# The first operands of a fused attention kernel: loaded as float32 on the sync queue and cast on VectorE and ScalarE

**Profiler page.** The page is one execution under the profiler, slowest core; times in us unless marked ns, Lnnn a source line. Parts: engine busy times, 40 slices in busy tenths (PEclk is TensorE's granted clock), DMA queues, the critical chain, the costliest instruction groups (busy, mean ns, idle before and its releaser), DMA issues.

```text
span 647.9 us, 18765 instructions; the slowest of 8 cores (640.1 to 647.9 us)
## 1 busy us (share of the span) xinstructions
PE 595.8 (92%) x6656; PEld 337.0 (52%) x6656; DVE 369.5 (57%) x794; ACT 523.4 (81%) x590; POOL 29.8 (5%) x50
## 2 busy tenths in 40 slices
PE   2699999999999999999999999899998998999943
PEld 0356555666555556665567555455554554555521
DVE  0246455655688886225562565854484447668474
ACT  0245899999999999999877789899998998899710
POOL 4000100000000000000000000110000100110000
PEclk9799999999999999999999999999998999899986
DMA  7999900111231110011200000142012400442324
GB/s 126 173 220 336 222 29 8 34 34 37 51 80 34 38 33 17 3 14 22 51 3 1 2 3 3 33 76 91 35 48 53 99 34 34 99 99 68 100 65 130
DMA packets 12472, 42.66 MB, mean 66 GB/s; under 512 B 1760, under 2 KB 1888, under 8 KB 11488
## 3 DMA queue, kind: packets, MB, share of 16 engines
q0 software_dynamic: 6480, 27.27, 21.4%
q1 hardware_dynamic: 5904, 14.20, 6.3%
HBM read 43.56 MB, written 8.39 MB: 80 GB/s over the span
## 4 chain that ended last, share of the span: by engine, by line
PE 75%; DVE 7%; ACT 6%; issue 6%; DMA 5%; DVEq 0%; POOL 0%; ACTq 0%; POOLq 0%; SPq 0%
PE ps_sc L511 19%; PE ps_j L465 19%; PE ps_pv L540 17%; PE ps_j L475 9%; PE ps_j L494 8%; ACT PT L570 6%; PE ps_sc L523 3%; DMA bv_s<-bvrep 2%; DMA wq<-wqg 2%; DVE on_s L680 1%; PE ps_j L485 1%; DVE bn L717 1%; DMA xr<-bfrep 1%; DVE bn L718 1%; DVE zf L641 0%
## 5 line engine op out<-in xcount | busy, mean ns | idle before, releaser
L570 ACT ACTIVATE PT<-ps_sc 128x1024 bf16<-128x1024 f32 x512 | 501.0, 1024 | 59.8 <-PE ps_sc L511 42.4
L540 PEld LDWEIGHTS ps_pv<-va,PT 128*128 128x128 bf16 x4096 | 186.9, 98 | 78.2 <-issue 12.5
L540 PE MATMUL ps_pv<-va,PT 128*128 128x65 bf16 x4096 | 204.4, 194 | 5.3 <-DVE on_s L680 3.7
L511 PE MATMUL ps_sc<-qT,kT 64*128 64x512 bf16 x896 | 175.6, 388 | 7.5 <-DVE qT L665 3.3
L465 PE MATMUL ps_j<-xT,wk 128*128 128x512 bf16 x256 | 78.3, 397 | 15.0 <-DMA xT<-xTc 12.8
L494 PE MATMUL ps_j<-wfq,yqT 128*128 128x512 bf16 x256 | 76.2, 402 | 6.9 <-DVE zf L641 5.6
L465 PE MATMUL ps_j<-xT,wq 128*128 128x512 bf16 x256 | 80.9, 389 | 0.0
L475 PE MATMUL ps_j<-wv,xT 128*128 128x256 bf16 x512 | 77.5, 282 | 0.0
L511 PEld LDWEIGHTS ps_sc<-qT,kT 64*128 64x128 bf16 x896 | 44.1, 93 | 40.5 <-issue 19.0
L626 DVE TENSOR_TENSOR va<-ps_j,bv_s 128x512 bf16<-128x512 f32 x32 | 22.1, 693 | 68.2 <-PE ps_j L475 42.0
L475 PEld LDWEIGHTS ps_j<-wv,xT 128*128 128x128 bf16 x512 | 42.7, 100 | 29.3 <-issue 24.4
(11 more groups left out here) (55 smaller groups left out, 308.3 us busy)
## 6 DMA issues: line engine op xcount, KB each, us to landing
xr<-x POOLq DMA_DIRECT2D x4, 2048.0 KB, 54.9
xr<-bfrep POOLq DMA_DIRECT2D x16, 512.0 KB, 5.2
out<-zf SPq DMA_DIRECT2D x16, 512.0 KB, 2.7
wst<-wfh SPq DMA_DIRECT2D x16, 256.0 KB, 2.6
xT<-xTc POOLq DMA_DIRECT2D x3, 1024.0 KB, 30.5
wk<-wkg POOLq DMA_DIRECT2D x8, 256.0 KB, 4.7
wq<-wqg POOLq DMA_DIRECT2D x8, 256.0 KB, 8.9
wv<-wvg POOLq DMA_DIRECT2D x4, 512.0 KB, 8.6
```

Of the source, the lines that this page charges most:

```text
L511: i = e.matmul(ps_sc[:, n % 2, half * 512:(half + 1) * 512], kT[r0:r0 + 64, g % 2, hp, kt * 128:(kt + 1) * 128], qT[r0:r0 + 64, q_block(2 ...
L540: i = e.matmul(ps_pv[:, half, t * 65:t * 65 + 65], PT[:, n % 4, half * 512 + t * 128:half * 512 + (t + 1) * 128], va[:, g % 2, kt, h * 65: ...
L570: e.activation(PT[:, n % 4, :], ps_sc[:, n % 2, :], AF.Exp, bias=SHIFT, scale=0.125).then_inc(exp_done, 1)
```

**Old kernel.**

| | us |
|---|---|
| median of 3 runs | 647.8 (647.04 to 647.93) |
| the profiled execution, its time | 649.48 |
| its span on the slowest core, core 6 | 647.9 |
| spans of its eight cores | 640.1 to 647.9 |
| busy on core 6: TensorE, weight loads, VectorE, ScalarE, GpSimd | 595.8, 337.0, 369.5, 523.4, 29.8 |

**Reference program.**

```python
xq = rope(x @ wq_w.T + wq_b); xk = rope(x @ wk_w.T + wk_b); xv = x @ wv_w.T + wv_b   # (2048, 1024)
scores = einsum('bqhd,bkhd->bhqk', xq, xk) / sqrt(64)
attn = softmax(scores)                                   # over the 2048 keys
y = layernorm(x + einsum('bhqk,bkhd->bqhd', attn, xv))
yq, wq8 = fp8_e4m3(y), fp8_e4m3(ffn_weight)
out = layernorm(y + yq @ wq8.T + ffn_bias)
```

**Change tried.** The first K weights (`wk[:, 0]`), the first Q weights (`wq[:, 0]`) and quarter 0 of x are loaded as float32 into three staging tiles, by plain loads at the head of the sync queue: K weights, x in four pieces of two 128-row chunks, with the Q weights ahead of the last piece. VectorE casts the K weights and chunks 0, 1, 4, 5 and 6 of x to bf16, ScalarE chunks 2 and 3, the Q weights, and chunk 7. The staging tiles lie in the last 24 KB (per partition) of `xr`, whose last two quarters are loaded only after the casts. GpSimd sets V's ones column first, and issues `wv` and what follows when the last piece of x has landed. The sync queue's loads of the first rotation table and the first quarter of V's bias no longer wait for a weight. TensorE no longer waits for the ones column at its start, but ahead of the first P times V.

```diff
--- before.py
+++ after.py
@@ -291,6 +291,10 @@
     lnv = sb("lnv", (128, 8))
     rstd = sb("rstd", (128, 8))
     xr = sb("xr", (128, NT, D))
+
+    x0_f = sb("x0_f", (128, NC, 512), offset=top[0] - 4 * 4096)
+    wk_f = sb("wk_f", (128, NC, 128), offset=top[0] - 5 * 4096)
+    wq_f = sb("wq_f", (128, NC, 128), offset=top[0] - 6 * 4096)
     xT_at = top[0]
     xT = sb("xT", (128, 4, NC, 512), BF16)
     kT = sb("kT", (128, 2, 2, S), BF16)
@@ -335,7 +339,8 @@
         ld_tab = [sem("ld_tab%d" % c) for c in range(4)]
         ld_wk = [sem("ld_wk%d" % c) for c in range(2)]
         ld_wq = [sem("ld_wq%d" % c) for c in range(4)]
-        ld_x0 = [sem("ld_x0_%d" % k) for k in range(2)]
+        ld_x0 = [sem("ld_x0_%d" % k) for k in range(4)]
+        ld_wkf, ld_wqf, cast_dve, cast_act = map(sem, ("ld_wkf", "ld_wqf", "cast_dve", "cast_act"))
         ld_x = [sem("ld_x%d" % c) for c in range(4)]
         ld_xr = [sem("ld_xr%d" % c) for c in range(4)]
         ld_wf = [sem("ld_wf%d" % c) for c in range(2)]
@@ -367,13 +372,29 @@
             elif BEFORE[j] is not None:
                 evicted(e, BEFORE[j])
 
+        def first_operands(e, cc):
+
+            if cc == 0:
+                e.wait_ge(cast_dve, 2)
+            elif cc == 2:
+                e.wait_ge(cast_act, 1)
+            elif cc == 4:
+                e.wait_ge(cast_dve, 3)
+            elif cc == 6:
+                e.wait_ge(cast_dve, 4)
+            elif cc == 7:
+                e.wait_ge(cast_act, 3)
+
         @block.sync
         def _(e):
+            e.dma_start(out=wk_f[:], in_=wk_h[0]).then_inc(ld_wkf, 16)
+            for k in range(4):
+                e.dma_start(out=x0_f[:, 2 * k:2 * k + 2], in_=xt_h[0, :, 2 * k:2 * k + 2]).then_inc(ld_x0[k], 16)
+                if k == 2:
+                    e.dma_start(out=wq_f[:], in_=wq_h[0]).then_inc(ld_wqf, 16)
             e.dma_start(out=bk_s[:], in_=bk_h).then_inc(ld_bias, 16)
             e.dma_start(out=bq_s[:], in_=bq_h).then_inc(ld_bias, 16)
-            e.wait_ge(ld_wk[0], 16)
             e.dma_start(out=tab[:, 0], in_=tab_h[:, 0]).then_inc(ld_tab[0], 16)
-            e.wait_ge(ld_wq[0], 16)
             e.dma_start(out=bv_s[:, 0:256], in_=bv_h[:, 0:256]).then_inc(ld_bv0, 16)
             e.wait_ge(ld_wq[1], 16)
             e.dma_start(out=tab[:, 1], in_=tab_h[:, 1]).then_inc(ld_tab[1], 16)
@@ -403,17 +424,17 @@
 
         @block.gpsimd
         def _(e):
-            e.dma_start(out=wk[:, 0], in_=wk_h[0]).then_inc(ld_wk[0], 16)
-            for k in range(2):
-                e.dma_start(out=xT[:, 0, 4 * k:4 * k + 4], in_=xt_h[0, :, 4 * k:4 * k + 4]).then_inc(ld_x0[k], 16)
-            e.dma_start(out=wq[:, 0], in_=wq_h[0]).then_inc(ld_wq[0], 16)
+            e.memset(va.ap().rearrange("p b t (h d) -> p (b t h) d", d=65)[:, :, 64:65], 1.0).then_inc(ones_ok, 1)
+            e.wait_ge(ld_x0[3], 16)
             e.dma_start(out=wv[:], in_=wv_h[0]).then_inc(ld_wv, 16)
             e.dma_start(out=wk[:, 1], in_=wk_h[1]).then_inc(ld_wk[1], 16)
             e.dma_start(out=wq[:, 1], in_=wq_h[1]).then_inc(ld_wq[1], 16)
-            e.memset(va.ap().rearrange("p b t (h d) -> p (b t h) d", d=65)[:, :, 64:65], 1.0).then_inc(ones_ok, 1)
             for c in range(1, 4):
                 e.dma_start(out=xT[:, c], in_=xt_h[c]).then_inc(ld_x[c], 16)
             for c in range(4):
+                if c == 2:
+                    e.wait_ge(cast_dve, 4)
+                    e.wait_ge(cast_act, 3)
                 e.dma_start(out=xr[:, 4 * c:4 * c + 4, :], in_=x_h[c]).then_inc(ld_xr[c], 16)
 
             def load_k(p):
@@ -441,8 +462,6 @@
 
         @block.tensor
         def _(e):
-            e.wait_ge(ones_ok, 1)
-
             def job_part(j, lo, hi):
                 job = JOBS[j]
                 kind, total = job[0], MMS[job[0]]
@@ -453,15 +472,17 @@
                     _, p, c = job
                     w = wk[:, p % 2] if kind == "K" else wq[:, p % 4]
                     if lo == 0:
-                        if kind == "K":
-                            e.wait_ge(ld_wk[p % 2], 16 * (p // 2 + 1))
-                        else:
-                            e.wait_ge(ld_wq[p % 4], 16 * (p // 4 + 1))
+                        if p and kind == "K":
+                            e.wait_ge(ld_wk[p % 2], 16 * (p // 2 + p % 2))
+                        elif p:
+                            e.wait_ge(ld_wq[p % 4], 16 * (p // 4 + (p % 4 > 0)))
                         if c:
                             e.wait_ge(ld_x[c], 16)
                     for cc in range(lo, hi):
-                        if j == 0 and cc % 4 == 0:
-                            e.wait_ge(ld_x0[cc // 4], 16)
+                        if j == 0:
+                            first_operands(e, cc)
+                        elif j == 1 and cc == 0:
+                            e.wait_ge(cast_act, 2)
                         i = e.matmul(ps, w[:, cc, :], xT[:, c, cc, :],
                                      start=(cc == 0), stop=(cc == NC - 1))
                 elif kind == "V":
@@ -527,6 +548,8 @@
                 i.then_inc(sc_done, 1)
 
             def pv(n):
+                if n == 0:
+                    e.wait_ge(ones_ok, 1)
                 b, kt = n // NT, n % NT
                 g, qc, hp = block_of(b)
                 e.wait_ge(exp_done, n + 1)
@@ -562,6 +585,12 @@
 
             e.wait_ge(warm_ok, 1)
             e.activation(lnv[:, 0:1], lnv[:, 0:1], AF.Exp, bias=0.0, scale=1.0)
+            e.wait_ge(ld_x0[1], 16)
+            e.activation(xT[:, 0, 2:4, :], x0_f[:, 2:4, :], AF.Copy, bias=0.0, scale=1.0).then_inc(cast_act, 1)
+            e.wait_ge(ld_wqf, 16)
+            e.activation(wq[:, 0], wq_f[:], AF.Copy, bias=0.0, scale=1.0).then_inc(cast_act, 1)
+            e.wait_ge(ld_x0[3], 16)
+            e.activation(xT[:, 0, 7, :], x0_f[:, 7, :], AF.Copy, bias=0.0, scale=1.0).then_inc(cast_act, 1)
             for n in range(-1, NEND):
                 if 0 <= n < NSTEP:
                     e.wait_ge(sc_done, n + 1)
@@ -600,6 +629,14 @@
         @block.vector
         def _(e):
             e.memset(lnv[:, 0:1], 0.0).then_inc(warm_ok, 1)
+            e.wait_ge(ld_wkf, 16)
+            e.tensor_copy(wk[:, 0], wk_f[:]).then_inc(cast_dve, 1)
+            e.wait_ge(ld_x0[0], 16)
+            e.tensor_copy(xT[:, 0, 0:2, :], x0_f[:, 0:2, :]).then_inc(cast_dve, 1)
+            e.wait_ge(ld_x0[2], 16)
+            e.tensor_copy(xT[:, 0, 4:6, :], x0_f[:, 4:6, :]).then_inc(cast_dve, 1)
+            e.wait_ge(ld_x0[3], 16)
+            e.tensor_copy(xT[:, 0, 6, :], x0_f[:, 6, :]).then_inc(cast_dve, 1)
 
             def evac(j):
                 job = JOBS[j]
```

**Outcome.** About level: a run takes 0.46% more time than it did.

The changed kernel took 650.6 us (median of 14 runs) beside 647.0 us of the kernel before on the same chips: the ratio is 1.0046, with a 95% interval of 1.0032 to 1.006. The change is slower by about 3.0 us, where 4.3 us less had been forecast.

A forecast was written before the change was run, and what follows sets the result against it. The prediction took TensorE to be held at the start by x's late landing and V's bias, and fully busy from 45 us. Gains of 3 + 1.9 - 0.6 = 4.3 us gave 643.5 us, between 641.0 and 646.6.

The forecast's parts named there:

- the third term: GpSimd's queue at the start: wv issued after x's last piece, up to 1 us lost, 0.6 in the sum.
- the first term: Start of the kernel: first operands land earlier by float32 loads, first scores 2.5 to 3 us earlier, 3 in the sum.
- From 45 us on TensorE is fully busy, so what the start gains reaches the end whole: From 45 us on: TensorE fully busy at the full clock, so the start's gain should reach the end whole.
- wv, issued after that landing, comes about when V wants it: V's weights at the start: wv lands at 19 to 20.5 us, about when V wants it; up to 1 us lost.
- The last piece lands at 12.2 to 13.6 us, the first scores come near 19.5: Sync queue's head: 3.1 MB at 295 to 340 GB/s from about 3 us; first scores 2.5 to 3 us earlier.
- strongest way to the other side: Start: float32 loads no faster, wv at 23.5, longer low clock; 3 us lost, 1.9 back, 649.3 us; slower given 0.06.
- V's bias is there, and 1.9 us of TensorE's wait go: Eviction of the first two V jobs: the bias has landed by then, so TensorE's 1.9 us wait goes.
- The low clock before 31 us: Stretch from 22.2 to 31.3 us, granted clock 0.66: moves along with the work, giving little either way.

The follow-up runs named there:

- the hold alone: Kernel before, with GpSimd waiting for the second half of x's first quarter before issuing wv, V's ones column still set behind wv: 650.7 us, ratio 1.0051.

**Why the prediction was wrong.**

**The main cause of the 3.0 us is the second rotation table, a load that the change doesn't touch.** The sync queue issues it when the second Q weights have landed, and these come after `wv` and the second K weights on GpSimd's queue. The change holds that queue until the last piece of x has landed (the hold). On four of the eight cores the table went out at 27.7 to 28.4 us, where it had gone out at 23.5 to 24.2, and landed near 42. VectorE waited 3.7 to 5.0 us for it, TensorE 2.1 to 3.9 us behind that, and then ran a K job in the low clock (3.30 instead of 1.90 us on the slowest core). With the table's wait taken out of the changed kernel, the kernel took 646.9 us (0.9988 of the kernel before, instead of 1.0046). With the table issued later in the old kernel (by 6.4 us in the mean of the cores) and nothing else done, it took 652.7 us (1.0094).

**Two terms of the sum failed.** The forecast was 3 us for earlier first operands, 1.9 for V's bias, less 0.6 for the hold: 4.3 us gained, where 3.0 were lost. Of these 7.3 us the table's late issue makes 3.8: it belongs to the third term. The other 3.5 are missing even with the table let go, when the gain was 0.8 us; the first term accounts for them by the traces, since its gain of 3 us did not come.

**"From 45 us on TensorE is fully busy, so what the start gains reaches the end whole": right as far as it goes.** What stood at the scores of step 12, near 65 us (1.8 us later in the mean, 2.6 us on the latest core) is about what stood at the end (3.0 us). But between the first scores and 45 us lay loads that had arrived just in time. I looked for the waits that the trace showed, and a load with little slack shows no wait. Its issue time did show: 23.48 us on the slowest core before, a landing about 13 us later, near 37 by estimate from the 12.6 to 14.7 us that it took on the cores that waited for it, and its first use at 40.0; on core 7 the old kernel already waited 0.36 us for it, 12.6 us after its issue at 23.25. The first use on the slowest core, then on core 7, both in the old kernel:

```profile
40.01 0.42 DVE L651 TENSOR_TENSOR t<-raw,tab_s 128x512 bf16<-128x512 bf16 x1
```

```profile
35.82 0.43 DVE L651 TENSOR_TENSOR t<-raw,tab_s 128x512 bf16<-128x512 bf16 x1 [0.36 <-DMA tab_s<-tab]
```

By these numbers a start 4 us earlier would have run into that table even had the first operands come as forecast; no run shows it.

**"wv, issued after that landing, comes about when V wants it", so the hold costs up to 1 us: the step that failed.** `wv` itself was in time, though only since the first scores were late too: it landed 7.9 us after its issue on the slowest core, where 6.6 had been reckoned, and V's first job, behind scores at 24.30, waited 0.18 us for it. I costed the hold by the one load right behind it. The loads behind that one (the second weights, the second quarter of x, for which a K job waited 1.00 us) and the loads of the other queue chained to their landing were not followed to their users. That term was 0.6 us in the sum; measured, the four cores that end last lose 5.2 us against the old kernel between the scores of step 2 (near 32 us) and step 5 (near 48 us), and letting the table alone go gives 3.8 us of kernel time back. Put into the old kernel alone, behind V's ones column, the hold gave 1.0014 of the time before, with V's bias landing early on seven cores; the bias let go alone gave 0.9975: there the hold cost 0.39%, 2.5 us.

**"The last piece lands at 12.2 to 13.6 us, the first scores come near 19.5": wrong.** It landed at 16.6 us on the slowest core and at 14.5 to 16.6 on the eight (15.7 in the mean), and the first scores came at 23.4 in the mean of the cores, 1.1 us later than before instead of about 2.8 earlier. In the old kernel the same three things (K weights, x's quarter, Q weights, 3.1 MB of float32) had all landed at 15.7 to 16.8 us (16.2 in the mean) through the casting loads. So the float32 loads brought these bytes in half a microsecond earlier in the mean and not 3. I had divided 3.1 MB by a rate taken from long stretches (295 to 340 GB/s). The changed kernel wrote at 212 GB/s over the first 16.5 us, and nothing before 2 us. The order took back more than that half: the K job's last matmuls now wait for all 3.1 MB and a cast, where they waited for 2.6 MB before, so they start at 17.20 us on the slowest core instead of 14.65. That this is what makes the first scores later is read from the traces; no run had another order. The forecast's strongest way to the other side had a late landing (at 14.5) and gave 649.3 us, but for `wv` and the clock, not for the table; its own terms, 3 us lost and 1.9 given back on 647.8, make 648.9.

**"V's bias is there, and 1.9 us of TensorE's wait go": right.** From the first to the third scores took 10.0 us before and 7.8 after, in the mean of the cores. With the bias's wait alone taken out of the old kernel, it took 0.9975 of its time, 1.6 us less. The 1.9 us were those of the slowest core; the wait of TensorE lay between 0 and 2.9 us on the eight. **The low clock before 31 us would "give little either way": not quite.** The step from the first to the second scores, with the two V jobs, took 6.3 us before and 5.6 after in the mean. The K job behind V's eviction took 3.21 us on the slowest core before, at the lower level, and 1.90 on the slowest after. The K job behind the table's wait then lost 1.4 us again.

**The sum.** The bias gives about 1.6 to 2.2 us, the later first scores cost 1.1 us (one profiled execution of each kernel): 0.5 to 1.1 us gained, and 0.8 were measured with the table's wait out. The table then takes 3.8 us. What is not settled is why the first 16.5 us moved so much less than the long stretches. Part of it lies behind the K weights: the first piece of x takes 3.8 us more than they do on the slowest core (9.95 against 6.16 us, by the casts), and it was not tried apart.

**What to carry to other kernels.**

When a change delays a queue, follow every load behind the delay, and every load on other queues that waits for one of them, to the instruction that uses it, and compare issue time plus the landing time seen in the trace with the time of use: here the load with no wait and 3 us of slack was the one that cost. Do it on every core: before, only core 7 showed a wait for it. Time the first loads by when the same bytes landed in the old trace, not by a steady rate. A wait that only orders loads by priority is worth trying without: here a 256 KB table hung on the last of three weights, and sending it at once gave 3.8 us back.

**What the runs showed of the hardware.**

**One core of each pair falls behind when GpSimd's queue starts late.** In the changed kernel the late cores were 1, 3, 4 and 6 and the others 0, 2, 5 and 7: one of (0,1), (2,3), (4,5) and (6,7) each. Core 7 issued `wv` at 15.15 us, core 6 at 16.53. The second Q weights had landed at 23.06 on core 7 and at 27.66 on core 6, 4.6 us apart for a start 1.4 us apart. The stretch from 16.5 to 20 us on core 7, beside core 3's above, where the DMA share was 0.04:

```profile
16.50:20.00 3.50, 2.30 (x8) 0.71 (x6) 1.81 (x6) 1.23 (x2) 3.50 (x8) 1.00 1.03 167
```

Four executions had the hold, and in each the late four were one of each pair. The hold in the old kernel with the ones column first had 1, 3, 5 and 7 late, the hold alone 0, 2, 5 and 6 (second Q weights landed at 27.1 to 28.8 us, on the others at 23.7 to 26.3), and the changed kernel with the table let go 0, 2, 5 and 7 (second quarter of x landed at 35.0 to 35.8 us, on the others at 32.0 to 32.8). So which of a pair is late changes from one to the next. In the old kernel without the hold the eight cores' times for the second Q weights lay within 22.3 to 24.2 us. The Trainium skill (Trainium Architecture — The Big Picture, "The hierarchy (trn2)") states that NC0 and NC1, NC2 and NC3 and so on share one HBM stack. The pairs in these traces agree with that; that the shared memory is the cause wasn't tried.

**Loads on the sync queue are slow behind a backlog of casting loads.** With no casting load under way the sync queue's 512 KB of K weights landed in 5.0 us. A 256 KB table issued under GpSimd's backlog landed 12.6 us later in the old kernel (core 7) and 12.6 to 14.7 us later in the changed one, on the cores that waited for it. With the first operands on the sync queue and GpSimd not held, the first table took 47 us, behind the 3.1 MB of its own queue, which had landed at 30.2. The Trainium skill (DMA: Bandwidth & Descriptors, "Issuing engines are not separate DMA queues") says that DMAs of the sync and GpSimd queues run on the same 16 DMA engines and interleave, so issuing from several engines saves only issue time. The traces agree: moving the first operands to the other queue brought them only half a microsecond earlier in the mean (15.7 instead of 16.2 us). They also show that the shares need not be equal: with GpSimd not held, core 4 wrote at 231 GB/s from 30.2 to 53.1 us, 5.3 MB, and what the sync queue landed in that time was two biases and the table, 0.26 MB.
